# A two-layer graph kernel: one node and edge phase in place of two, and x[src] gathered with its edge position from 132-number rows

## What was changed

The node phase and the dst phase become one phase of 98 steps with three slots each. In the first 49 steps a step holds two blocks of x[dst] and one unit of 512 node rows, in the last 49 it holds three units (196 units in all). Statistics of the twelve row groups of a step are turned into scales once per step, one step ahead. A unit's `h @ root + bias` is computed twice, into `p_o` for the negative part and into `p_f`, which also adds y. x is given to the kernel a second time as rows of 132 numbers, copied to `tab_aug`; the number of each node's last edge is scattered into column 128 of those rows after the x[dst] gathers; and the gat1 phase gathers these rows by src, takes the position from them and writes `tab_xs` itself. The counting of edges uses one buffer fewer and works in halves.

```diff
--- before.py
+++ after.py
+AW = 132
...
+        @block.scalar
+        def _(eng):
+            for k in range(EARLY_PIECES):
+                copy_rows(eng, keep, inp, tab, k)
...
-            eng.scalar_tensor_tensor(end[:, :], goes_on[:, :], float(FAR), here[:, :],
-                                     ALU.mult, ALU.add).then_inc(ready, 1)
+            link(eng.scalar_tensor_tensor(end[:, :], goes_on[:, :], float(FAR), here[:, :], ALU.mult, ALU.add))
+            eng.tensor_scalar(keep["place"][:, :], end[:, :], float(AW), float(F), ALU.mult, ALU.add).then_inc(ready, 1)
...
-def nodes_phase(nc, keep, inp, tab, out):
...
-def dst_phase(nc, keep, inp, tab):
...
+def step_variance(eng, link, st, t):
...
+def step_guess(eng, st, t):
...
+    eng.wait_ge(st.var_ready, t + 1)
+    eng.activation(st.log[:, :], st.var[t % 2][:, :], ACT.Ln).then_inc(st.log_ready, 1)
+    eng.wait_ge(st.log_ready, t + 1)
+    eng.activation(st.guess[:, :], st.log[:, :], ACT.Exp, scale=-0.5).then_inc(st.guess_ready, 1)
...
+STEPS = 3 * NB
+HALF_STEPS = NB // 2
+UNITS = 2 * NB
+PIECES = 50
+EARLY_PIECES = 16
...
+def slot_block(n):
...
+    return 2 * (n // 3) + n % 3 if 0 <= n < 3 * HALF_STEPS and n % 3 < 2 else None
...
+def slot_unit(n):
...
+    if not 0 <= n < STEPS:
+        return None
+    if n < 3 * HALF_STEPS:
+        return n // 3 if n % 3 == 2 else None
+    return n - 2 * HALF_STEPS
...
+def copy_rows(eng, keep, inp, tab, k):
...
+    rows = slice(k * (N // PIECES), (k + 1) * (N // PIECES))
+    wide = lambda t: t[rows, :].rearrange("(a n) k -> a (n k)", a=80)
+    eng.dma_start(wide(tab["aug"]), wide(inp["x_aug"])).then_inc(keep["aug_copied"], 16)
...
+def first_phase(nc, keep, inp, tab, out):
...
+    XD, XN, YN, HN, HT, LOW, RES = 7, 6, 7, 3, 3, 2, 4
...
+            for n in range(STEPS + 5):
+                t, b, u = n // 3, slot_block(n), slot_unit(n)
+                if b is not None:
+                    s = b % XD
+                    eng.wait_ge(gathered[s], 64 * (b // XD + 1))
+                    eng.dma_start(tab["xd"][b, :, :], flat(xd[s])).then_inc(spilled[s], 16)
+                if u is not None and u + XN < UNITS:
+                    load(u + XN)
+                if n % 3 == 1 and EARLY_PIECES + t < PIECES:
+                    copy_rows(eng, keep, inp, tab, EARLY_PIECES + t)
...
         @block.gpsimd
...
             for b in range(NB):
+                s = b % XD
+                if b >= XD:
+                    eng.wait_ge(h_ready, 3 * ((b - XD) // 2) + (b - XD) % 2 + 1)
+                    eng.wait_ge(spilled[s], 16 * (b // XD))
                 for j in range(J):
...
+            eng.wait_ge(keep["aug_copied"], 16 * PIECES)
+            for at in range(TILES):
+                eng.indirect_dma_start(
+                    tab["aug"].rearrange("n (k a) -> (n k) a", a=1),
+                    bass.IndirectOffsetOnAxis(ap=keep["place"][:, at:at + 1], axis=0),
+                    keep["numbers"][:, at:at + 1].bitcast(m.fp32), None,
+                    bounds_check=N * AW - 1, oob_is_err=False).then_inc(placed, 16)
+            eng.wait_ge(placed, 16 * TILES)
...
+            def negative_part(u):
+                eng.wait_ge(o_ready, u + 1)
+                after(eng, res_ready, u - LOW + 1)
+                eng.scalar_tensor_tensor(flat(low[u % LOW]), flat(p_o), 0.0, flat(alpha1),
+                                         ALU.min, ALU.mult).then_inc(low_ready, 1)
+            def result(u):
+                eng.wait_ge(low_ready, u + 1)
+                after(eng, stored[u % RES], 16 * (u // RES))
+                eng.tensor_tensor(flat(res[u % RES]), flat(p_f[u % 2]), flat(low[u % LOW]), ALU.add).then_inc(res_ready, 1)
+            for t in range(-1, NB + 2):
+                if on(t):
+                    step_scale(eng, link, st, t)
+                for k in range(3):
+                    done = slot_unit(3 * t + k - 2)
+                    if done is not None:
+                        negative_part(done)
+                    if not on(t + 1):
+                        if done is not None:
+                            result(done)
+                        continue
+                    n = 3 * t + 3 + k
+                    raw, b, u = st.raw[(t + 1) % 2], slot_block(n), slot_unit(n)
+                    if b is not None:
+                        eng.wait_ge(gathered[b % XD], 64 * (b // XD + 1))
+                        rows = xd[b % XD]
+                    else:
+                        eng.wait_ge(xn_loaded[u % XN], 16 * (u // XN + 1))
+                        after(eng, o_ready, u - YN + 1)
+                        eng.tensor_tensor(flat(y[u % YN]), flat(xn[u % XN]), p_bm[:, :], ALU.add).then_inc(y_ready, 1)
+                        rows = y[u % YN]
+                    if done is not None:
+                        result(done)
+                    if b is None:
+                        eng.wait_ge(y_ready, u + 1)
+                    for j in range(J):
+                        last = eng.bn_stats(raw[:, J * k + j, :], rows[:, j, :])
+                if on(t + 1):
+                    link.mark(last)
+                    step_variance(eng, link, st, t + 1)
+                for k in (2 * t, 2 * t + 1):
+                    counts_vector(eng, link, ct, keep, k)
...
+            for n in range(-1, STEPS + 2):
+                t, k = n // 3, n % 3
+                if 0 <= n < STEPS:
+                    b, u = slot_block(n), slot_unit(n)
+                    after(eng, turned, n - HN + 1)
+                    step_relu(eng, st, h[n % HN], y[u % YN] if b is None else xd[b % XD], t, k).then_inc(h_ready, 1)
+                b, u = slot_block(n - 1), slot_unit(n - 1)
+                if 0 <= n - 1 < STEPS:
+                    if u is not None:
+                        after(eng, o_ready, u - HT + 1)
+                        to = hTn[u % HT]
+                    else:
+                        after(eng, z_ready, b - 1)
+                        to = hTd[b % 2]
+                    eng.wait_ge(turned, n)
+                    eng.activation(flat(to), p_t[(n - 1) % 2][:, :], ACT.Copy).then_inc(copied, 1)
+                b = slot_block(n - 2)
+                if b is not None and b % GB == GB - 1:
+                    eng.wait_ge(z_ready, b + 1)
+                    eng.activation(keep["er"][:, b // GB, :], p_z[:, :], ACT.Copy).then_inc(er_ready, 1)
+                if n == -1 or k == 1 and on(t + 1):
+                    step_guess(eng, st, t + 1)
...
+            eng.matmul(p_bm[:, :], keep["ones3"][:, :], keep["bm3"][:, :, :], start=True, stop=True).then_inc(bm_ready, 1)
+            for n in range(STEPS + 1):
+                if n < STEPS:
+                    eng.wait_ge(h_ready, n + 1)
+                    after(eng, copied, n - 1)
                     for j in range(J):
+                        last = eng.transpose(p_t[n % 2][:, j * 128:j * 128 + 128], h[n % HN][:, j, :], keep["ident"][:, :])
                     last.then_inc(turned, 1)
+                b, u = slot_block(n - 1), slot_unit(n - 1)
+                if b is not None:
+                    eng.wait_ge(copied, n)
+                    if b % GB == 0:
+                        after(eng, er_ready, b // GB)
+                    eng.matmul(p_z[:, :], slide(keep, 1, b), flat(hTd[b % 2]), start=b % GB == 0, stop=b % GB == GB - 1).then_inc(z_ready, 1)
+                if u is not None:
+                    eng.wait_ge(copied, n)
+                    after(eng, res_ready, u - 1)
+                    f = p_f[u % 2]
+                    eng.matmul(f[:, :, :], keep["ones3"][:, :], keep["bias3"][:, :, :], start=True, stop=False)
+                    for j in range(J):
+                        eng.matmul(f[:, j, :], hTn[u % HT][:, j, :], keep["root"][:, :], start=False, stop=False)
+                    eng.matmul(f[:, :, :], keep["ident"][:, :], y[u % YN][:, :, :], start=False, stop=True)
+                    after(eng, low_ready, u)
+                    eng.matmul(p_o[:, :, :], keep["ones3"][:, :], keep["bias3"][:, :, :], start=True, stop=False)
+                    for j in range(J):
+                        last = eng.matmul(p_o[:, j, :], hTn[u % HT][:, j, :], keep["root"][:, :], start=False, stop=j == J - 1)
+                    last.then_inc(o_ready, 1)
...
 def gat1_phase(nc, keep, tab):
...
-        x = [m.sb(f"x{s}", [128, J, F]) for s in range(WAYS)]
+        x = [m.sb(f"x{s}", [128, J, AW]) for s in range(WAYS)]
...
-            def load(b):
+            def spill(b):
                 s = b % WAYS
-                after(eng, h_ready, b - WAYS + 1)
-                eng.dma_start(x[s][:, :, :].rearrange("p j f -> p (j f)"), tab["xs"][b, :, :]).then_inc(x_loaded[s], 16)
-            for b in range(WAYS):
-                load(b)
+                eng.wait_ge(gathered[s], 64 * (b // WAYS + 1))
+                eng.dma_start(tab["xs"][b].rearrange("p (j f) -> p j f", f=F), x[s][:, :, 0:F]).then_inc(spilled[s], 16)
...
-            for at in range(TILES):
```

(197 more changed lines are left out.)

354 lines of the change are left out of this document (81 added, 273 removed).

## What the kernel has to compute

```python
h = relu(layernorm(x))
x1 = gat_layer(h, src, dst, w, W1, al1, ar1)   # softmax over each dst's edges, 8 heads, sum, relu
x2 = gat_layer(x1, src, dst, w, W2, al2, ar2)
x = x + concat([x1, x2]) @ Wm + bm             # only nodes with incoming edges differ from x + bm
h = relu(layernorm(x))
agg = segment_sum((h[src] @ W[edge_type]) * norm, dst)
o = agg + h @ root + bias
x = x + where(o >= 0, o, alpha * o)
```

## Where the time went without the edit

| | |
|---|---|
| median of 3 runs | 4466.44 us (4457.73 to 4474.09) |
| profiled execution, and its span | 4482.43 us, span 4480.4 us |
| busy share of the span: PE, DVE, ACT, POOL | 68%, 64%, 41%, 62% |
| VectorE operation on 128x512 that reads PSUM (L1721) | 682 ns |
| BATCH_NORM_STATS2 of 128 numbers (L615) | 281 ns |
| one bias product of 512 columns in the node phase (L538) | 670 ns |
| last eviction of the gat1 phase (L1299), start | 2413.15 us |

### Its profile

The page is one execution under the profiler, slowest core; times in us unless marked ns, Lnnn a source line. Parts: engine busy times, 40 slices in busy tenths (PEclk is TensorE's granted clock), DMA queues, the critical chain, the costliest instruction groups (busy, mean ns, idle before and its releaser), DMA issues. The chain is left out here.

```text
span 4480.4 us, 50783 instructions
## 1 busy us (share of the span) xinstructions
PE 3050.1 (68%) x11526; PEld 1774.2 (40%) x11526; DVE 2858.7 (64%) x7671; ACT 1836.0 (41%) x4227; POOL 2796.7 (62%) x2748
## 2 busy tenths in 40 slices
PE   0644555666634465578884587896788888888887
PEld 0433444454521132233332255564344444444443
DVE  3655666677734433267876144554888888888887
ACT  0433333444424344478772143443343433433333
POOL 0765666777758877577772777740556566555554
PEclk9655555555656555589997599999999999999999
DMA  4544555555542243247663999975434444444442
GB/s 56 130 118 116 126 128 126 138 145 145 150 150 87 86 155 102 84 137 224 199 204 118 53 185 168 189 182 157 111 101 110 113 108 118 113 111 115 117 111 74
DMA packets 502240, 577.98 MB, mean 129 GB/s; under 512 B 160737, under 2 KB 317321, under 8 KB 501675
## 3 DMA queue, kind: packets, MB, share of 16 engines
q1 hardware_dynamic: 414314, 455.41, 33.4%
q0 software_dynamic: 87808, 121.25, 18.2%
HBM read 300.54 MB, written 206.55 MB: 113 GB/s over the span
## 5 line engine op out<-in xcount | busy, mean ns | idle before, releaser
L1885 PE MATMUL rg_p_msg<-rg_of_rel,keep_wrel 128*128 128x512 f32 x1568 | 789.8, 606 | 0.3 <-DVE rg_of_rel L1721 0.2
L1680 POOL DMA_INDIRECT rg_far<-tab_delta,rg_at_edge x392 | 383.6, 979 | 513.0 <-issue 353.7
L444 POOL DMA_INDIRECT nd_xs<-in_x,nd_ids x392 | 398.7, 1017 | 315.3 <-issue 199.3
L1721 DVE SCALAR_TENSOR_TENSOR rg_of_rel<-rg_p_kind,rg_hT 128x512 f32<-128x512 f32 x784 | 534.0, 682 | 1.7 <-ACT rg_hT L1828 1.7
L1693 POOL DMA_INDIRECT out<-rg_res,rg_ends x392 | 397.5, 1014 | 201.0 <-issue 177.5
L870 POOL DMA_INDIRECT ds_x<-in_x,keep_dst_at x392 | 422.6, 1078 | 157.8 <-issue 115.6
L1472 POOL DMA_INDIRECT g_x<-tab_x,keep_at x392 | 381.8, 974 | 207.1 <-issue 116.8
L1208 POOL DMA_INDIRECT keep_at<-tab_pos,keep_src_at x392 | 392.7, 1002 | 163.7 <-issue 131.2
L448 POOL DMA_INDIRECT tab_pos<-nd_ids,nd_ends x392 | 419.5, 1070 | 119.4 <-issue 118.5
L1824 ACT ACTIVATE rg_h<-rg_y,rg_shift,rg_scale 128x128 f32<-128x128 f32 x784 | 312.3, 481 | 380.8 <-DVE rg_shift L353 380.8
L538 PE MATMUL nd_p_o<-keep_bias,keep_ones 3*125 3x512 bf16 x200 | 134.1, 670 | 473.9 <-ACT nd_hT L517 473.9
(11 more groups left out here) (250 smaller groups left out, 6729.0 us busy)
## 6 DMA issues: line engine op xcount, KB each, us to landing
g_wide<-g_weight SPq DMA_DIRECT2D x196, 256.0 KB
nd_x<-in_x SPq DMA_DIRECT2D x100, 500.0 KB
out<-nd_res SPq DMA_DIRECT2D x100, 500.0 KB
tab_xs<-nd_xs SPq DMA_DIRECT2D x98, 256.0 KB, 19.5
tab_xd<-ds_x SPq DMA_DIRECT2D x98, 256.0 KB, 2.1
g_x<-tab_xs SPq DMA_DIRECT2D x98, 256.0 KB, 4.6
tab_x1f<-g_x1f SPq DMA_DIRECT2D x98, 256.0 KB
tab_x<-g_x1e SPq DMA_DIRECT2D x98, 256.0 KB, 4.0
```

The source lines that it names most:

```text
L444: eng.indirect_dma_start(xs[s][:, j, :], None, inp["x"][:, :], bass.IndirectOffsetOnAxis(ap=ids[s][:, j:j + 1], axis=0)).then_inc(gathered ...
L1680: eng.indirect_dma_start(far[u][:, j, :], None, tab["delta"][:, :], bass.IndirectOffsetOnAxis(ap=at_edge[u][:, j:j + 1], axis=0)).then_inc ...
L1721: eng.scalar_tensor_tensor(of_rel[:, r, :], p_kind[u][:, :], float(r), hT[u][:, 0, :], ALU.is_equal, ALU.mult).then_inc(of_rel_ready, 1)
L1885: last = eng.matmul(p_msg[u][:, :], keep["wrel"][:, r, :], of_rel[:, r, :], start=(r == 0), stop=(r == R - 1))
```

## Measured

Run time went up by 4.2%.

The changed kernel takes 4652.54 us, median of 4 runs (4651.74 to 4655.39), against 4466.68 us before: ratio 1.0418, interval 1.0398 to 1.0438, 186 us slower. The profiled execution took 4651.76 us with a span of 4649.8 us.

The account below looks back on a forecast made before the run. TensorE and one closed chain were taken to set the merged phase. Its +200 to +720 us and gat1's about +60 us, on 4,466.68 us before, led to 4,880 us predicted, range 4,520 to 5,120.

Parts of the forecast that it names:

- a closed chain: Merged phase: with TensorE sets the pace in place of GpSimd's issue; 1,980 to 2,500 us against 1,780.
- The wait: Merged phase, once per step: TensorE idle for an estimated 7 us while ScalarE waits for the next step's variance.
- the price of a unit: Merged phase, 512 rows on TensorE: about 8.2 us at the lower clock, about 5.8 us at the higher.
- The first half: Merged phase, 49 steps with two blocks and a unit: 15 to 18.6 us each, 740 to 910 us.
- The doubled root product: Merged phase, each unit: root product run twice, eight products at 0.515 us (lower clock) or 0.43 us (higher).
- the lag: gat1, after 525 us of gathers: 24 more steps of about 3 us; the phase grows by about 60 us.
- The way to the other side: Merged phase: chain hides, TensorE at higher clock without gaps, 1,440 us; kernel about 4,200 us; chance of faster 0.14.

## Review

### Why the prediction had the direction and missed the size

- **What sets the merged phase.** It was said that GpSimd's issue paced the node pass and the x[dst] pass before, and that after the change TensorE and a closed chain would set the phase that replaces them: once per step ScalarE waits for the next step's variance, VectorE writes that only after the negative part of a unit that TensorE has just ended, and the relu that TensorE needs next stands behind it in ScalarE's order. For the time before, this is not quite so: in the node pass GpSimd also waited 116 us for a load of edge numbers. The rest is what happened, and the chain is the main cause that the kernel became slower and not faster. In the second half of the merged phase, 49 steps of three units of 512 node rows, TensorE waits 5.6 us in every step of 20.48 us; in the whole phase it waits 608.5 us, while GpSimd, freed of 392 gathers, stands 549.6 us at the phase's end. With the same work on every engine, the scales taken one slot later and the statistics put ahead of the negative parts, the kernel took 4,085.06 us in place of 4,652.54, and 0.9135 of the kernel before (0.9113 to 0.9158). Moving the scales alone gave 4,414.23 us, in one execution. The change's expected gain is there; the order of a few instructions on two engines held it back.

- **The wait.** It was estimated at 7 us a step, from one operation to the next; the trace shows 5.61 us. This was nearly right: 1.4 us a step, 69 us over the 49.

- **The step that failed: the price of a unit.** A unit (four transposes, eight root products, two bias products and y) was put at 5.8 us at the higher clock, with root products at 0.43 us each, and at 8.2 us at the lower one, so 1,200 to 1,550 us for the second half. A unit took 4.11 us, and 6.5 us only as the first after a wait; the second half took 1,020 us. The 0.43 us was the busy time of a group in the relation phase of the kernel before, divided by its count. There each root product (two records) stands alone between other products, and the next one starts 0.22 us after it while its own busy time is 0.38 us:

```profile
3808.92 0.38 PE L1862 MATMUL rg_p_o<-keep_root,rg_hT 128*128 128x128 f32 x2
3809.14 0.39 PE L1863 MATMUL rg_p_o<-keep_ident,rg_agg 128*128 128x128 f32 x2
3809.36 1.02 PE L1885 MATMUL rg_p_msg<-rg_of_rel,keep_wrel 128*128 128x512 f32 x2
```

  In the merged phase four in a row take 1.16 us, 0.29 us each. The lower price was applied to whole steps, while the granted clock of such a step was 0.52 only in the 5.2 us behind the wait and 1.00 in the 9.7 us after that. Three units of 6.48, 4.11 and 4.28 us and 5.61 us of waiting are the 20.48 us. Even at the low end of the sum three units were 17.4 us where 14.9 were measured, 124 us over the 49 steps.

- **The first half**, steps with two blocks of x[dst] and one unit, was put at 740 to 910 us and 40 us of counting; it took 794 us. The phase as a whole came to 44 us over the two phases that it replaces, where 200 to 720 us were said; the second half is where they part.

- **The doubled root product** is in that sum, and the wait does not come from it: with the second product left out the kernel took 4,433.69 us in one execution, 219 us less, and the 5.61 us wait stood unchanged. Those 219 us are more than the 186 us lost, so leaving it out was enough to bring the time back too; the chain is the larger of the two, with 567 us and no work left out.

- **gat1** was expected to grow by about 60 us because its blocks now wait for GpSimd's gathers, with 24 steps of its lag behind the last; the terms given, 525 us of gathers and 24 steps of 3 us against 547 us, make 50. Up to its last copy of x1 rows out of PSUM it grew by 77 us (546.0 to 623.5 us): the gathers took 507.5 us, and behind the last came 116 us where 72 were counted. With plain transfers of rows in order it took 552.0 us, and with the new writing left out 622.4 us: the gathers pace it, not the bytes. GpSimd issues them back to back, 389.6 us and 115.6 us of gaps. The mechanism was right, the price of the lag too low.

- **What was not foreseen: the start.** The prediction has no term for the 16 early copies of the 132-number rows, which run while the weights are loaded. With all pieces copied inside the merged phase that phase started at 79.8 us in place of 130.5, took no longer (1,821.1 against 1,824.2 us), and the kernel took 4,596.17 us in place of 4,652.54. Against the kernel before, the start is 44 us longer. The Trainium skill, page "DMA: Bandwidth & Descriptors", section "Issuing engines are not separate DMA queues", says that DMAs started by different engines end up on the same 16 DMA engines and interleave, so that a second issuer saves only issue time. The start agrees: with the copies on ScalarE's queue the last small load of SyncE's queue has landed at 66.6 us, without them at 18.3.

- **The way to the other side**, the chain hidden and TensorE at the higher clock without gaps, was priced at 1,440 us for the merged phase and about 4,200 us for the kernel. With the chain opened by hand the phase took 1,255.3 us and the kernel 4,085 us. The 12 us of an early step were close (12.2 us); a late unit, 5.8 us in that sum too, took 4.4 us. What decided was that the order as written does not hide the chain.

So +44 us at the start, +44 in the merged phase, +79 up to gat2 and +2 behind it make the 169 us between the two profiled executions. The forecast was +413 us, and its terms came to 260 to 780 us, because it put 200 to 720 us where 44 were. The 44 us of the start, which it did not have, made the miss look smaller: what it did price, the merged phase and gat1, came to about 123 us.

### What to carry to other kernels

When work is merged to free one engine, follow the program order of each engine through one step and look for the instruction whose operand is made from another engine's newest output: everything behind it waits too. Here one such line and the place of four operations were worth 567 us of 4,653, without an operation less. Price a product from a stretch in which it runs as it will run, many in a row, not from a busy total in a mixed one. And give a bulk copy "in the background" a price where small loads are on the path: here, sent from another engine's queue, it cost the start 51 us.

### What the runs showed of the hardware

- TensorE's products ran slower right after each wait. In the 5.2 us behind a wait of 5.6 us the granted clock was 0.52, close to the 1.2 GHz level, and eight records of 128 columns took 2.08 us; in the 9.7 us after that it was 1.00, the 2.4 GHz level, and eight took 1.16 us. Over the second half of the merged phase the granted clock was 0.83; with the waits gone it was 0.99, and the same 1,192 records took 173.3 in place of 217.4 us. A repeated wait thus costs more than its length: taking the scales one slot later took 152 us off TensorE's waits for the relu and 229 us off the phase.
- An issue on one queue can itself be held: SyncE's issue of the 64 KB root weights took 18.12 us with the copies from ScalarE's queue under way, and 0.33 us without them, in the kernel before and in the one with the copies moved into the merged phase.
- In gat1 a gather of 128 rows costs GpSimd 0.99 us and a gap of 0.3 us, so 392 of them 505 us; a plain transfer of 512 rows from the same engine took it 0.75 us.
